# Order of the support stage, its last store, and the filters of the tail, in a two-layer graph kernel

## The diff under test

Four places are touched. (1) The host gives x once more, ordered by partition (`x_p`); each 256 KB of x is issued just ahead of its piece, the first piece comes as four loads of one tile with a semaphore each, and the wait for the split projections moves from ahead of chunk 1 into `pos_products(0)`. (2) In the last chunk of the support stage `make_e` of chunk 6 stands behind seven masks and not five; `pos_products` is issued as seven pieces and, one plain product later, the eighth; `sum_e`, `turn_e` and the product for the maximum stand between parts of `ns_products`. The sum of the negative counts and `minus_e` are moved, the latter to ScalarE. (3) The last chunk of `ns_t` is put into a free part of the ring, and its store is waited for where it is read in the tail, and by the next writer of that place. (4) In the tail, one filter fewer is made among the gates (at chunks 0, 1 and 4), and the last chunk's turn of x moves behind `graph(4)`, its projection between two halves of `graph(5)`.

```diff
         def _(sp):
-            for n in range(X_SINGLE):
-                tiles = slice((n + 1) * PIECE, (n + 2) * PIECE)
-                sp.dma_start(x_sb[:, tiles, :], x_rows[:, tiles, :]).then_inc(x_ready[n], 16)
-                load_piece(sp, dram, pieces, loaded, n)
-            for tiles in X_REST:
-                sp.dma_start(x_sb[:, tiles, :], x_rows[:, tiles, :]).then_inc(x_ready[X_SINGLE], 16)
+            for n in range(NPIECE):
+                tiles = slice((n + 1) % NPIECE * PIECE, ((n + 1) % NPIECE + 1) * PIECE)
+                if n >= RING:
+                    sp.wait_ge(masked, n - RING + 1)
+                    sp.wait_ge(signed, n - RING + 1)
+                    sp.wait_ge(ns_done, n - RING + 1)
+                sp.dma_start(x_sb[:, tiles, :], dram["x_p"][:, tiles, :]).then_inc(x_ready[n], 16)
+                if n:
+                    load_piece(sp, dram, pieces, loaded, n)
+                else:
+                    for j in range(PIECE):
+                        sp.dma_start(pieces[:, 0, j, :], dram["adj_c"][0, :, PIECE + j, :]).then_inc(first_loaded[j], 16)
+                if n == UV_AFTER:
+                    sp.dma_start(x_t, dram["x_t"]).then_inc(x_t_ready, 16)
...
             act.wait_ge(small, 11)
             nc.scalar.activation(value[:, :, :], dist[:, :, :], ACT.Exp, bias=top_col[:, :]).then_inc(exps, 1)
+            act.wait_ge(e_kept, 2)
+            nc.scalar.mul(minus_e[:, :, :], keep["e_cols"][:, :, :], -1.0).then_inc(exps, 1)
+            act.wait_ge(ns_stored[0], 16 * (NCHUNK // 2))
+            act.wait_ge(ns_stored[1], 16 * (NCHUNK // 2 - 1))
             ns_take_out(NCHUNK - 1)
-            for b in range(2):
-                act.wait_ge(ns_stored[b], 16 * (NCHUNK // 2))
...
-                if c and g == 4:
+                if c and g == (4 if c < NCHUNK - 1 else NPIECE - 2):
                     make_e(c - 1)
...
-            pe.wait_ge(const_ready, 80)
-            pe.wait_ge(split, 2 * NPART - 1)
             end = NCHUNK - 1
...
-            pos_products(end)
+            pos_products(end, 0, NPIECE - 1)
             turn_e(end - 1)
-            ns_products(NPIECE * end + LAST_EARLY)
+            at = NPIECE * end + LAST_EARLY
+            ns_products(at, 0, 1)
+            pos_products(end, NPIECE - 1)
+            ns_products(at, 1, 2)
             sum_e(end)
-            ns_products(NPIECE * end + LAST_EARLY + 1)
+            ns_products(at, 2)
             turn_e(end)
+            ns_products(at + 1, 0, 1)
             pe.wait_ge(filled, 4)
             pe.wait_ge(top_set, 1)
             nc.tensor.matmul(end_ps[:, NE:2 * NE], wide_ones[:, :], top_diag[:, :], start=True, stop=True).then_inc(topped, 1)
-            ns_products(NPIECE * end + LAST_EARLY + 2)
+            ns_products(at + 1, 1)
+            ns_products(at + 2)
...
     def load_in(sp, c):
+        if c == NCHUNK - 1:
+            sp.wait_ge(keep["ns_stored"][1], 16 * (NCHUNK // 2))
...
-READY = 4
-READY_IN = {0: (0, 1), 1: (2,), 2: (3,)}
+READY = 3
+FILTERED_IN = {0: 0, 1: 1, 4: 2}
...
             make_cell("edge", c)
-            for u in READY_IN.get(c, ()):
-                square_a(u)
+            if c in FILTERED_IN:
+                square_a(FILTERED_IN[c])
...
         graph(3, 0)
         features(end - 1)
+        graph(4, 0)
         turn_x(end)
-        graph(4, 0)
+        graph(5, 0, tiles=range(0, 2))
         project(end)
-        graph(5, 0)
+        graph(5, 0, tiles=range(2, PIECE))
         features(end)
```

More of the change, by code:

```diff
@@ L82, in load_piece, with loads_of @@
     engine.dma_start(pieces[:, n % RING, :, :], dram["adj_c"][c, :, g * PIECE:(g + 1) * PIECE, :]).then_inc(loaded[n % RING], 16)
+def loads_of(n):
+    return 16 * (n // RING + (1 if n % RING else 0))
 def wait_piece(engine, loaded, cleared, n):
@@ L90, in wait_piece @@
     else:
-        engine.wait_ge(loaded[n % RING], 16 * (n // RING + 1))
-X_SINGLE = 4
-X_REST = (slice((X_SINGLE + 1) * PIECE, NB), slice(0, PIECE))
+        engine.wait_ge(loaded[n % RING], loads_of(n))
 UV_AFTER = NPIECE - 1
@@ L121, in tables_in, with last_ns_in @@
     return tables
+def last_ns_in(ring):
+    c = NCHUNK - 1
+    return ring[:, SUMS_SLOT + c // PIECE, c % PIECE, :]
 def support_phase(nc, sem, dram, keep):
     w_ready, x_t_ready, const_ready = sem("a_w"), sem("a_x_t"), sem("a_const")
-    x_ready = [sem(f"a_x{n}") for n in range(X_SINGLE + 1)]
+    x_ready = [sem(f"a_x{n}") for n in range(NPIECE)]
     exps, parts_made, small = sem("a_exps"), sem("a_parts"), sem("a_small")
     loaded = [sem(f"a_loaded{s}") for s in range(RING)]
+    first_loaded = [sem(f"a_first_loaded{j}") for j in range(PIECE)]
     folded, folded_out, uv_done, uv_out, split = (sem("a_" + n) for n in ("folded", "folded_out", "uv_done", "uv_out", "split"))
@@ L138, in support_phase @@
     flag_step, totals, topped, top_set, e_kept = (sem("a_" + n) for n in ("flag_step", "totals", "topped", "top_set", "e_kept"))
-    ns_stored = [sem("a_ns_stored0"), sem("a_ns_stored1")]
+    ns_stored = keep["ns_stored"]
     with ExitStack() as ctx:
         m = Mem(nc, ctx)
-        pieces, x_t = keep["ring"], keep["flat"][:, ES_AT:ES_AT + N]
+        pieces, x_t, last_ns = keep["ring"], keep["flat"][:, ES_AT:ES_AT + N], last_ns_in(keep["ring"])
         w_t = m.sb("w_t", [P, HEADS, H])
@@ L174, in _ @@
         def _(sp):
-            x_rows = dram["x"].rearrange("(t p) f -> p t f", p=P)
-            for n in range(X_SINGLE):
-                tiles = slice((n + 1) * PIECE, (n + 2) * PIECE)
-                sp.dma_start(x_sb[:, tiles, :], x_rows[:, tiles, :]).then_inc(x_ready[n], 16)
-                load_piece(sp, dram, pieces, loaded, n)
-            for tiles in X_REST:
-                sp.dma_start(x_sb[:, tiles, :], x_rows[:, tiles, :]).then_inc(x_ready[X_SINGLE], 16)
-            for n in range(X_SINGLE, RING):
-                load_piece(sp, dram, pieces, loaded, n)
-            for n in range(RING, NPIECES):
+            for n in range(NPIECE):
[12 more added lines that the diff above has]
+                    sp.dma_start(x_t, dram["x_t"]).then_inc(x_t_ready, 16)
+            for n in range(NPIECE, NPIECES):
                 sp.wait_ge(masked, n - RING + 1)
@@ L188, in _ @@
                 load_piece(sp, dram, pieces, loaded, n)
-                if n == UV_AFTER:
-                    sp.dma_start(x_t, dram["x_t"]).then_inc(x_t_ready, 16)
         @block.gpsimd
@@ L198, in _ @@
                     continue
-                pool.wait_ge(loaded[n % RING], 16 * (n // RING + 1))
+                pool.wait_ge(loaded[n % RING], loads_of(n))
                 for r in range(CHUNK):
@@ L206, in count_below @@
             def count_below(n):
-                wait_piece(act, loaded, cleared, n)
+                if n:
+                    wait_piece(act, loaded, cleared, n)
                 if n:
@@ L213, in ns_take_out @@
             def ns_take_out(c):
-                b = c % 2
+                b, out = c % 2, ns_sb[c % 2][:, :] if c < NCHUNK - 1 else last_ns
                 act.wait_ge(ns_done, NPIECE * (c + 1))
-                if c >= 2:
+                if c == NCHUNK - 1:
+                    act.wait_ge(masked, NPIECES)
+                    act.wait_ge(signed, NPIECES)
+                elif c >= 2:
                     act.wait_ge(ns_stored[b], 16 * (c // 2))
-                nc.scalar.copy(ns_sb[b][:, :], ns_ps[b][:, :]).then_inc(ns_out, 1)
+                nc.scalar.copy(out, ns_ps[b][:, :]).then_inc(ns_out, 1)
                 act.wait_ge(ns_out, c + 1)
-                act.dma_start(dram["ns_t"][:, c * CW:(c + 1) * CW], ns_sb[b][:, :]).then_inc(ns_stored[b], 16)
+                act.dma_start(dram["ns_t"][:, c * CW:(c + 1) * CW], out).then_inc(ns_stored[b], 16)
             def pos_take_out(c):
@@ L226, in pos_take_out @@
                 nc.scalar.copy(prod_sb[c % 2][:, :], pos_ps[c % 2][:, :]).then_inc(prod_out, 1)
-            act.wait_ge(loaded[0], 16)
+            for j in range(PIECE):
+                act.wait_ge(first_loaded[j], 16)
             act.dma_start(off_diag[:, :], dram["off_diag"]).then_inc(const_ready, 16)
@@ L259, in make_mask @@
                 c, g = piece_of(n)
-                wait_piece(dve, loaded, cleared, n)
+                if n:
+                    wait_piece(dve, loaded, cleared, n)
+                else:
+                    for j in range(PIECE):
+                        dve.wait_ge(first_loaded[j], 16)
                 nc.vector.tensor_scalar(mask[:, c, g * PIECE:(g + 1) * PIECE, :], pieces[:, n % RING, :, :], 0.0, None, ALU.is_gt, saturate=False
@@ L302, in _ @@
                 c, g = divmod(n, NPIECE)
-                if c and g == 4:
+                if c and g == (4 if c < NCHUNK - 1 else NPIECE - 2):
                     make_e(c - 1)
-            dve.wait_ge(signed, NPIECES)
-            nc.vector.tensor_reduce(below[:, :], below_zero[:, :], AX_X, ALU.add).then_inc(flag_step, 1)
             make_e(NCHUNK - 1)
@@ L311, in _ @@
```

(77 more changed lines are left out.)

## What the kernel has to compute

```python
# layer 0
node_support = node_adj_norm @ h                      # adj without its diagonal
edge_output = _gru_cell(node_support, h, edge_...)
hW = h @ W                                            # per head
hp = (node_adj > 0).astype(hW.dtype) @ hW
hm = (node_adj < 0).astype(hW.dtype) @ hW
e_plus = leaky_relu(concatenate([hp, hm], axis=1) @ a, ALPHA)[:, 0]
att = softmax(where(edge_adj > 0, e_plus[None, :], NEG_INF), axis=1)   # and e_minus where < 0
edge_support = edge_support + att * edge_adj @ hW     # over three heads, then / HEADS
node_output = _gru_cell(edge_support, h, node_...)
x = layernorm(x + de[:, None] * edge_output + dn[:, None] * node_output)
# layer 1
filt = tanh(adj * adj) * (adj > 0)                    # the 350 largest of each row are kept
h2 = tanh(h @ W_proj + b_proj)
feat = relu(new_adj @ (h2 @ W_gcn) + b_gcn)
x = layernorm(x + feat)
```

## Baseline

| | before |
|---|---|
| median of 3 runs | 1381.37 us (1381.19 to 1383.83) |
| profiled execution: its own time | 1383.14 us |
| profiled execution: its span | 1381.5 us |
| mean granted TensorE clock | 0.987 |
| TensorE busy | 1341.9 us, 97% |
| VectorE busy | 1028.3 us, 74% |
| ScalarE busy | 961.0 us, 70% |
| DMA | 228.91 MB, mean 166 GB/s |

### Its profile

One profiled execution on the slowest core, in us unless ns is written; L12 is line 12 of the kernel. 1 busy time (PEld: TensorE's weight loads), 2 busy tenths in 40 slices (PEclk: granted clock), 3 DMA queues, 4 the chain that ended last, 5 costly groups with the idle time before them and its releaser, 6 DMA issues.

```text
span 1381.5 us, 11293 instructions
## 1 busy us (share of the span) xinstructions
PE 1341.9 (97%) x3716; PEld 624.3 (45%) x3716; DVE 1028.3 (74%) x1327; ACT 961.0 (70%) x1086; POOL 91.5 (7%) x188
## 2 busy tenths in 40 slices
PE   7999999989999999999999999999998999999996
PEld 3544444355544444444444444444443454444455
DVE  3234433446599899998999989999958876688882
ACT  4355545406698888899888898898945656466662
POOL 0000001000010010010100100100102441000000
PEclk9899999999999999999999999999999999999998
DMA  9687887334324224342242323322132326888860
GB/s 364 245 281 272 281 282 278 130 102 168 110 93 163 92 91 143 108 145 92 95 157 99 137 92 119 140 92 96 57 122 91 137 90 236 302 302 302 304 198 17
DMA packets 49321, 228.91 MB, mean 166 GB/s; under 512 B 10536, under 2 KB 20456, under 8 KB 23528
## 3 DMA queue, kind: packets, MB, share of 16 engines
q1 hardware_dynamic: 46688, 225.55, 46.8%
q10 hardware_dynamic: 2568, 2.58, 0.5%
HBM read 223.82 MB, written 4.29 MB: 165 GB/s over the span
## 4 chain that ended last, share of the span: by engine, by line
PE 72%; DVE 5%; issue 1%; POOL 1%; ACT 1%; POOLq 0%; DVEq 0%; ACTq 0%
PE t_y_ps L1715 46%; PE t_y_ps L1284 11%; PE t_y_ps L1693 4%; PE rows_ps L1284 2%; PE t_y_ps L1235 2%; DVE mask L1154 2%; PE t_es_ps L1686 1%; PE t_y_ps L1237 1%; PE rows_ps L1237 1%; DVE mask L1633 0%; PE t_es_ps L1268 0%; PE t_y_ps L1261 0%; PE t_y_ps L1294 0%; PE t_y_ps L1246 0%; DVE mask L1619 0%
## 5 line engine op out<-in xcount | busy, mean ns | idle before, releaser
L1715 PE MATMUL t_y_ps<-mask,x_sb 128*128 128x512 f32 x1536 | 663.0, 592 | 0.6 <-DVE mask L1633 0.6
L1715 PEld LDWEIGHTS t_y_ps<-mask,x_sb 128*128 128x128 f32 x1536 | 290.2, 190 | 364.4 <-issue 343.5
L1633 DVE TENSOR_TENSOR mask<-mask 128x1536 f32<-128x1536 f32 x256 | 450.5, 1761 | 2.0 <-ACT mask L1517 2.0
L1517 ACT ACTIVATE mask<-mask,ones 128x1536 f32<-128x1536 f32 x256 | 399.8, 1562 | 0.0
L1510 ACT ACTIVATE mask<-mask,pieces 128x512 f32<-128x512 f32 x352 | 241.4, 712 | 31.7 <-PE t_y_ps L1715 28.4
L383 PE MATMUL ns_ps<-pieces,x_sb 128*128 128x512 f32 x512 | 231.9, 608 | 10.1 <-DMA pieces<-in_adj_c 7.9
L1619 DVE TENSOR_SCALAR mask<-mask,e_cols 128x512 f32<-128x512 f32 x416 | 189.5, 489 | 56.6 <-PE t_y_ps L1715 45.4
L1284 PE MATMUL t_y_ps<-mask 128*128 128x512 f32 (+1 forms) x448 | 180.9, 562 | 0.0
L383 PEld LDWEIGHTS ns_ps<-pieces,x_sb 128*128 128x128 f32 x512 | 96.8, 194 | 133.0 <-issue 132.6
L210 ACT ACTIVATE signs<-pieces 128x2048 fp8e4<-128x2048 f32 x64 | 122.3, 1911 | 30.7 <-DMA pieces<-in_adj_c 15.5
L1154 DVE SCALAR_TENSOR_TENSOR mask<-mask 128x2048 f32<-128x2048 f32 x64 | 142.4, 2285 | 0.0
(11 more groups left out here) (163 smaller groups left out, 660.3 us busy)
## 6 DMA issues: line engine op xcount, KB each, us to landing
mask<-in_adj_c SPq DMA_DIRECT2D x128, 1024.0 KB, 4.8
pieces<-in_adj_c SPq DMA_DIRECT2D x64, 1024.0 KB, 4.9
mask<-scratch_shifts SPq DMA_DIRECT2D x8, 1536.0 KB, 7.3
mask<-in_x_t SPq DMA_DIRECT2D x1, 2048.0 KB, 16.4
scratch_ns_t<-ns_sb ACTq DMA_DIRECT2D x8, 256.0 KB, 5.9
pieces<-in_x_t SPq DMA_DIRECT2D x8, 256.0 KB, 2.9
pieces<-scratch_ns_t SPq DMA_DIRECT2D x8, 256.0 KB, 4.2
out<-x_sb SPq DMA_DIRECT2D x7, 256.0 KB, 6.0
```

Of the source, the lines that this page charges most:

```text
L1517: nc.scalar.activation(t, t, ACT.Exp, bias=ones[:, :], scale=-1.0).then_inc(exped, 1)
L1633: nc.vector.tensor_tensor(term(n), term(n), a, ALU.mult).then_inc(terms, 1)
L1715: mm = nc.tensor.matmul(y_ps[c % 2][h][:, :], x_sb[:, k, :], term(n)[:, h, :], start=k == 0, stop=k == NB - 1)
```

## Expected

TensorE, busy for 97% of the span, was taken as the bound; 2.5 + 2.3 + 2.6 + 1.4 - 0.5 + 2.3 + 3 - 0.5 + 1.5 = 14.6 us off 1381.4 gave 1366.8, predicted as 1367.0 us, range 1361.5 to 1373.0.

## Timing with the edit

New time over old: 0.9896, so faster.

The changed kernel took 1368.05 us (median of 4, 1366.89 to 1368.95) against 1382.17 us for the kernel before on the same chip: 14.1 us less, a ratio of 0.9896 with a 95% interval of 0.9879 to 0.9913. The profiled execution took 1368.95 us, its span is 1367.2 us. The forecast was 1367.0 us.

The account below looks back on a forecast made before the run.

Parts of the forecast that it names:

- The start: Kernel's start: first product 2 us earlier, later load's wait 0.5, wait for split projections ahead of chunk 1 covered, 2.3.
- the store's wait: Middle stage's start, 4.0 us late: without the store's landing a copy and about 1.7 us remain, gain 2.3.
- The end of the support stage without the store: Support stage's end: last mask's wait goes, 2.6 us; mask product 1.91 not 3.34, 1.4; less 0.5 for score waits.
- The tail's gates: Tail's turns of cells, waiting 5.4 us behind VectorE: fewer squares gain 3 us, the new square at chunk 4 costs 0.5.
- The last turn of x: Tail: the 1.8 us wait ahead of the last turn of x is covered by graph(4), counted as 1.5 us.
- The strongest way to the other side: Whole kernel: a denser stream lowers the mean granted clock from 0.987 by 1.5%, adding some 20 us, ending at 1387 us.

## Looking back

### Why the prediction was right

**The main cause.** TensorE stood idle in some ten places where the change acts, and the change closed or shortened most of them: 39.6 us of idle time before, 26.8 after, with the same 3716 matmuls. Cutting the traces before and after at the same instructions gives 14.3 us: 5.0 at the end of the support stage, 1.7 right behind it, where TensorE's clock no longer falls, 5.4 in the tail, 1.8 at the start, 0.4 in the long middle. With only the last chunk's order and the store's wait changed the kernel took 1375.28 against 1382.34 us (with the order alone 1377.79, with the store's wait alone 1382.07, both against 1382.69); with only the tail changed 1374.39, with only the start changed 1378.09, both against 1382.69.

**The total, 14.6 forecast and 14.1 measured.** By the traces it was right in part by luck, because errors cancelled. The start was set too high by 3.0 us (4.8 forecast, 1.8 found) and the store's wait by 0.9; the clock behind the change of stage, 1.7 us, was left out, and the gates gave 1.2 more than forecast. The parts run singly add to more than the whole (20.0 us by the medians), which neither the prediction nor the runs account for.

**The end of the support stage without the store: 3.5 forecast, 3.64 measured** with the new order alone. The wait of 2.6 us for the last mask went, and the mask product went from 3.34 to 2.10 us (1.70 + 0.40).

**The store's wait: 2.3 forecast as a term of its own.** This is the step whose mechanism failed. The prediction said that without the store's landing a copy and the stage's change of about 1.7 us would remain of the 4.0 us gap. Taken out alone, the store's wait was worth 0.06 us up to the next stage's first product, because VectorE ended its own work at 283.6 us and the store landed at 283.4. With the new order alone VectorE ended some 8 us earlier (6.2 of them inside the stage, 1.8 from that trace's earlier start), and the store then held the stage by itself: the gap was still 3.9 us. Only both together made it 2.6 us, worth 1.38 us more than the order alone. So 2.6 us remained and not 1.7: in the changed kernel's trace ScalarE's copy (0.58 us) begins 0.16 us after the last product, the issue of the store takes 0.34, and the first sums product starts 1.44 us after that issue has ended.

**The clock behind that gap: not in the sum, 1.4 to 1.7 us.** Behind the gaps of 3.9 and 4.0 us, in the five kernels that have them, the granted clock was at 0.50, the lower of its two levels (1.2 GHz), for over 3 us, and the first 40 sums products took 10.27 to 10.53 us. Behind the gap of 2.6 us it stayed at 1.00 in all three traces that have it, and the 40 took 8.84 us. The loss had been there to be read in the granted clock of the stretch, and the prediction let it be.

**The start: 4.8 forecast** (2.0 for the first product, 0.5 for the later load, 2.3 for the wait for the split projections). The first product did come 2.0 us earlier, and the 2.3 us wait vanished. Up to the first mask product, though, the five traces with the old start have a mean of 60.8 us and the three with the new one 57.9, and these means mix stretches at half clock of different length. With equal lengths the new start is worth 1.8 and 2.7 us in the two traces of the changed kernel (59.02 and 58.17 against 60.82, the mean of the three old starts that also had 13.7 us at half clock) and 2.65 when it is the only change (56.37 against 59.02, both with 10.2 us). The loads: the narrow projection products started only 0.5 to 1.5 us earlier, as the second piece came later (the wait in front of it was 0.2 to 1.4 us) and a later one was waited for as well (0.2 to 0.4). The moved wait: from the start of these products to the first mask product 1.25 us were saved, not 2.3 (21.96 against 20.71 us; 20.30 against 19.07 where the clock was low for only 10.2 us). The wait lay wholly in a stretch in which the granted clock was 0.50, and the products that fill it there run at half speed, so it was worth about half its length. The term was thus too large by 2 to 3 us in the traces. The runs alone don't show that: with only the start changed the kernel gained 4.6 us by the medians, with an interval of 2.6 to 5.7 that holds the forecast 4.8.

**The tail's gates: 3 less 0.5 forecast, 3.7 measured** up to the first layer-1 product. Two squares of a piece (2.28 us each) left chunks 0 and 2 for the cost of one at chunk 4. The turns' waits went from 2.6, 0.65 and 2.1 us to 0.7, 2.3 and none, and a 0.6 us wait for a gate's product went too; the square added at chunk 4 cost nothing (59.5 us from chunk 2's turn to the first layer-1 product in both traces). Idle time fell by 2.9 of the 3.7 us; what made up the other 0.8 was not told apart. Both traces have one fall of the clock among the gates. With only the tail changed there was none, and the tail gained 1.5 us more. The gap left at chunk 1 is one square long: the profile after has it on the chain of waits, between that chunk's cell and its next gate.

```profile
1040.41 2.28 DVE mask L1192
```

**The last turn of x: 1.5 forecast, 1.75 measured.** Its 1.8 us wait is gone, covered by the product put in front of it.

**The strongest way to the other side**, a lower clock from a denser stream, did not come: the mean granted clock rose from 0.987 to 0.989.

### What to carry to other kernels

- Two things that end a stage at the same time hide one another. Before a wait is priced, look at what ends next: 2.3 us were read for the store, and 0.1 us was there until VectorE's end had been moved as well.
- A gap on TensorE has a second price behind it, when the granted clock of the next stretch is at its lower level. Price the gap with that stretch: here 1.7 us more at the change of stage. A gap that lies inside a stretch at half clock is worth less than its length: 2.3 us of idle time gave 1.25 us.
- Where loads set the pace, the first product's start is worth only what the pieces behind it allow; and single traces of the same start differed by up to 3.3 us, so look at how long the clock was low in each before they are compared.

### What the runs showed of the hardware

- A gap of about 2.35 us on TensorE was followed by a fall of the clock to its lower level in two traces and not in a third, by the same code of the tail: 3.35 against 1.88 us for the four products behind it. A gap of 2.6 us ahead of chunk 0's turn was followed by a fall in all five traces of kernels with the old tail. The gap of 2.56 us ahead of the last mask product was followed by a slow product (3.03 to 3.59 us, not 1.91) in all four traces that have it, the gap of 2.55 us at the change of stage by no fall in all three. The length of such a gap did not settle what it cost. The page "TensorE: Matmul & The Clock Gate" of the Trainium skill, in the section "What's actually happening", names two levels and says that the moment of change varies with where the first products fall. The traces agree on the levels (1.00 and 0.50 are the only ones granted) and on a moment that varies; that it hangs on where the products fall, no run here shows.
- In all eight traces the clock fell to 0.50 within 2.3 to 4.6 us of the first of the 64 narrow projection products, with TensorE busy all the time (4.00 us of each 4.00 in the changed kernel from 36 to 56 us), so a fall came here without idle time. The level came back only after 10.2 to 17.1 us, some way into the wide products that followed. Each of the two longer stretches cost 1.65 us more up to the first mask product than the next shorter one (20.30, 21.96 and 23.60 us from the first narrow product).
- Loads into the core's memory ran at 412 to 440 GB/s, 420 on the mean, for 20 us (28 to 48 us in the changed kernel). The page "DMA: Bandwidth & Descriptors" of the Trainium skill, in the section "Where 436 GB/s comes from", puts the bound of such loads at about 358 GB/s, though it also speaks of a measured 425 GB/s. With one core at work the trace has the higher rate, and the measurement decides here.
